# Other orders of the steps on three engines of a pipelined four-layer kernel, with operations, buffers and semaphores kept

## The chip, the cores and the metric

The kernel runs on one core of a Trainium2 chip. Its engines are TensorE (PE in the rows; its weight loads are PEld), VectorE (DVE), ScalarE (ACT), GpSimd (POOL) and SyncE (SP), which issues the DMAs. The metric is the device time of one execution in microseconds (us), the median of several runs.

## What is computed

The input is 32 sequences of 256 tokens with 128 features, in fp32. Four layers follow each other, each with a layer norm ahead and a residual sum:

```
x = x + L0_attn(layernorm(x))   # 16 heads of 64, heads' q and k normed, tanh-clamped scores, softmax
x = x + L0_ffn(layernorm(x))    # 4-head attention with one shared key/value head, then a mixture:
                                # 1 shared + 8 experts, top 2 by a softmax router
x = x + L1_attn(layernorm(x))   # one head, theta = 0.5 + 0.2 sigmoid + 0.15 tanh + 0.1 relu, softmax
x = x + L1_ffn(layernorm(x))    # mixture of 8 experts of 2 x 128 hidden features, top 2
```

## The kernel before

The 8192 tokens are cut into 16 units of 4 tiles of 128 tokens (two sequences of 256). A unit goes through two halves. Half A is the first attention (steps `a_...`), half B the other three layers (steps `f_...`, `l_...` and `m_...`, where `m_...:0,...` is the mixture of the second layer and `m_...:1,...` that of the fourth). The kernel is software-pipelined: in pass i every engine works on half B of unit i and half A of unit i+1, in one interleaved list. There are 15 such passes (unit 0 to 14 in B); ahead of them stands half A of unit 0 alone, and behind them half B of unit 15 alone.

What runs when is set by three tables of words, `PE_ORDER`, `ACT_ORDER` and `DVE_ORDER`. Each word is a step with its arguments. An engine runs its part of the steps in the order of its table; GpSimd has no table of its own and takes its steps in the order of `DVE_ORDER`. All engines are in-order: a step that waits for a semaphore holds up all that stands behind it on that engine. The tables don't change what a step waits for; the semaphores do that.

The steps that this text speaks of, with the lines that the profile shows:

- `f_turn`, `f_values`, `f_out`: PE turns the attention weights of the second layer (L690), multiplies them with the values (L703) and with the output weights (L711). VectorE's part of `f_values` ends in L1083, its part of `f_out` is L1089 and L1090. Then ScalarE's `f_norm` (L896), VectorE's `f_norm` (L1094), GpSimd's power (L502) and VectorE's `f_centre` (L1099) follow each other, before PE can turn the result in `m_turn_x:0` (L657).
- `m_router:0`: twelve small matmuls on PE (first row L525, `WH,xTh`, 128x128). They wait for the low half of the turned input, which VectorE's `m_turn_x` writes last (`xTl`, L1046). The router's answer goes over VectorE (`m_router`), ScalarE's `m_top_a` (L933), VectorE's `m_top_a`, `m_top_b`, ScalarE's `m_top_b` (L938) and VectorE's `m_top_c`, whose products of two tiles are L1209 and L1211.
- `m_up:k,s`: PE makes the gate and the value of a hidden block (six matmuls, L525, 128x512), ScalarE the tanh of the gate (L946), VectorE two products (L1218, L1224). The next `m_up` on PE waits for both products, since gate and value have one bank each. `m_down:k,e` multiplies back (PE L784, VectorE L1239).
- `a_scores:g`: PE's scores of a head pair (L592); ScalarE's step of that name is the tanh of pair g (L854) and the exponential of pair g-1 (L845). GpSimd's `a_add:g` sums the key halves of pair g (L496), and `a_values:g` on PE (L604) needs the exponential of pair g and ScalarE's `a_keep:g-1` (L867).
- `a_qk`, `a_scale`, `a_pairs`: VectorE sums the squares (L999, L1000), GpSimd takes the power -0.5 (L491, in `head_norms`), VectorE multiplies (`a_scale`, L1005), PE turns (`a_pairs`, L578), and ScalarE (L838) or VectorE (L1012) copies.
- `l_scores`, `l_theta`, `l_exp`, `l_turn`, `l_values`: the third layer, with PE's lines L728, L736 and L747, VectorE's L1123 to L1129 (`l_theta`), L1135 (`l_turn:0`), and ScalarE's L914 (`l_exp`). `l_norm2` and `l_centre2` (L1038) norm its result for the last mixture.
- `warm:where,k`: two matmuls of 128x512 of a weight with itself (L791) into a bank that nobody reads. They wait for nothing and nobody waits for them.

Of the kernel before, what the change touches and what calls it, by code (L numbers as in the profile page):

```python
# [71 lines left out]
def pieces(a, b, vector, count):  # L72
# [20 lines left out]
    a_qk:0,0,0 a_qk:0,0,1 f_turn_x a_qk:0,1,0 f_project f_scores:0 f_scores:1 warm:0,0 warm:0,2 warm:0,1  # L93
    warm:0,3 a_qk:0,1,1 f_turn:0 f_turn:1 a_v:0 f_scores:2 a_v:1 f_scores:3 a_pairs:0,0,0 f_values:0
    a_pairs:0,0,1 f_turn:2 f_turn:3 a_pairs:0,1,0 f_values:1 a_pairs:0,1,1 f_out warm:3,1 a_scores:0 a_scores:1
    warm:3,0 warm:3,3 a_scores:2 m_turn_x:0 a_values:0 m_router:0 m_up:0,0 a_scores:3 a_values:1 a_scores:4
    m_up:0,1 m_down:0,0 m_up:0,2 a_values:2 a_scores:5 a_values:3 a_scores:6 m_down:0,1 m_up:0,3 m_down:0,2
    m_up:0,4 a_values:4 a_scores:7 a_values:5 m_down:0,3 m_up:0,5 a_values:6 m_down:0,4 m_up:0,6 m_down:0,5
    m_up:0,7 a_values:7 m_down:0,6 a_turn:1 a_sums:0 m_up:0,8 m_down:0,7 a_share:0 m_down:0,8 a_out:0 a_qk:1,0,0
    a_qk:1,0,1 l_turn_x warm:1,1 a_qk:1,1,0 l_project a_qk:1,1,1 a_v:2 l_scores:0 warm:1,3 a_v:3 l_scores:1  # L100
    warm:1,6 warm:1,0 a_pairs:1,0,0 a_pairs:1,0,1 warm:1,4 l_turn:0 warm:1,2 warm:1,5 l_values:0 l_turn:1
    a_pairs:1,1,0 l_values:1 a_pairs:1,1,1 l_out warm:2,0 a_scores:8 a_scores:9 warm:2,2 a_scores:10 a_values:8
    m_turn_x:1 a_scores:11 a_values:9 m_router:1 m_up:1,0 a_scores:12 m_up:1,1 a_values:10 a_scores:13 m_up:1,2
    m_down:1,0 m_up:1,3 a_values:11 m_up:1,4 a_scores:14 a_values:12 m_up:1,5 m_down:1,1 m_up:1,6 a_scores:15
    m_up:1,7 m_down:1,2 m_up:1,8 a_values:13 m_up:1,9 m_down:1,3 m_up:1,10 m_down:1,4 m_up:1,11 a_values:14
    m_up:1,12 m_down:1,5 m_up:1,13 a_values:15 m_up:1,14 a_turn:0+ a_sums:1 m_down:1,6 a_share:1 m_up:1,15
    a_out:1 m_down:1,7
# [1234 lines left out]
```

## Time and profile before

| | us |
|---|---|
| median of three runs | 2956.11 (2956.06 to 2957.92) |
| the profiled execution, its own time | 2956.53 |
| its span, first to last instruction | 2954.7 |
| PE busy in the span | 2764.9 |
| VectorE busy | 2175.5 |
| ScalarE busy | 1483.2 |
| GpSimd busy | 831.8 |

The span is 1.8 us shorter than the execution's own time, and that execution took 0.4 us more than the median. Busy time is a mean over all stages; one pass of the pipeline is 177.10 us long, and where PE waits in it has to be read stage by stage.

### The profile page before, as it was taken

The numbers are of one execution on the slowest core, as the hardware profiler recorded it, in microseconds if no ns is written. First come the engines' busy times: TensorE is split into PE (matmuls) and PEld (weight loads), VectorE is DVE, ScalarE is ACT, GpSimd is POOL, SyncE is SP. The second block draws the span as 40 slices with busy tenths as digits, with TensorE's granted clock in tenths as the row PEclk, the third lists the DMA queues.
The fourth block names the chain that finished last, engine by engine and source line by source line (L and its number), as shares of the span: only waits on it lengthen the run. The fifth ranks groups of instructions, "written<-read, shape, count | busy, mean of one in ns | idle before, by whom it ended". The sixth has DMA issues, their size and how long they took to land.

```text
span 2954.7 us, 48419 instructions
## 1 busy us (share of the span) xinstructions
PE 2764.9 (94%) x18912; PEld 2053.2 (69%) x18912; DVE 2175.5 (74%) x5148; ACT 1483.2 (50%) x2561; POOL 831.8 (28%) x502
## 2 busy tenths in 40 slices
...
PEclk9999999999999999999999999999999999999979
...
DMA packets 19396, 19.13 MB, mean 6 GB/s; under 512 B 1121, under 2 KB 17889, under 8 KB 19041
## 3 DMA queue, kind: packets, MB, share of 16 engines
...
## 4 chain that ended last, share of the span: by engine, by line
PE 73%; DVE 14%; ACT 7%; issue 4%; POOL 3%; DMA 0%; SPq 0%; POOLq 0%; DVEq 0%; ACTq 0%
PE PS L525 29%; PE PS L784 12%; PE PS L604 8%; PE PS L592 5%; PE PS L639 4%; PE PS L578 3%; ACT arena L879 3%; PE PS L616 2%; POOL prs L502 2%; DVE xn L1038 2%; PE PS L791 2%; PE PS L657 1%; PE PS L681 1%; PE PS L703 1%; DVE arena L1082 1%
## 5 line engine op out<-in xcount | busy, mean ns | idle before, releaser
L946 ACT ACTIVATE arena<-PS 128x512 f32<-128x512 f32 x400 | 239.0, 597 | 651.5 <-PE PS L525 651.5
L1218 DVE SCALAR_TENSOR_TENSOR arena<-arena,PS 128x512 f32<-128x512 f32 x400 | 273.8, 684 | 234.3 <-ACT arena L946 233.0
L784 PEld LDWEIGHTS PS<-WF,arena 128*128 128x128 f32 x3200 | 386.2, 192 | 80.4 <-issue 69.3
L491 POOL TENSOR_TENSOR rn<-ss,half_neg 128x16 f32<-128x16 f32 x128 | 384.0, 3018 | 194.0 <-DVE ss L1000 194.0
L784 PE MATMUL PS<-WF,arena 128*128 128x128 f32 x3200 | 417.4, 280 | 14.2 <-DVE xr L1239 12.4
L525 PE MATMUL PS<-xTh,WH 128*128 128x512 f32 x864 | 380.8, 441 | 11.4 <-DVE arena L1218 10.6
L1239 DVE SCALAR_TENSOR_TENSOR xr<-PS,comb,xr 128x128 f32<-128x128 f32 x1024 | 287.6, 343 | 118.7 <-PE PS L784 118.3
L502 POOL TENSOR_TENSOR prs<-parg,half_neg 128x8 f32<-128x8 f32 (+1 forms) x64 | 74.8, 1169 | 1032.0 <-DVE parg L1104 506.9
L525 PE MATMUL PS<-xTh,WL 128*128 128x512 f32 x864 | 343.6, 398 | 0.0
L525 PE MATMUL PS<-xTl,WH 128*128 128x512 f32 x864 | 343.5, 398 | 0.0
L854 ACT ACTIVATE pT<-PS 128x1024 f32<-128x1024 f32 x256 | 258.2, 1020 | 124.1 <-PE PS L592 123.5
L496 POOL TENSOR_TENSOR arena<-pT 128x512 f32<-128x512 f32 x128 | 165.2, 1295 | 507.4 <-ACT pT L845 507.4
L592 PE MATMUL PS<-arena 64*128 64x256 f32 x2048 | 285.3, 403 | 6.6 <-ACT pT L854 3.1
L604 PE MATMUL PS<-pT,vx 128*64 128x256 f32 x2048 | 277.5, 392 | 13.3 <-ACT pT L845 8.5
L1224 DVE TENSOR_TENSOR arena<-arena,PS 128x512 f32<-128x512 f32 x400 | 274.7, 687 | 13.8
L845 ACT ACTIVATE pT<-pT 128x1024 f32<-128x1024 f32 x256 | 270.6, 1057 | 0.0
L823 ACT ACTIVATE arena<-PS 128x512 f32<-128x512 f32 x256 | 143.8, 598 | 249.9 <-PE PS L525 245.1
L592 PEld LDWEIGHTS PS<-arena 64*128 64x128 f32 x2048 | 184.7, 189 | 99.4 <-issue 63.5
L496 POOL TENSOR_TENSOR key_sums<-pT 128x512 f32<-128x512 f32 x128 | 167.3, 1307 | 281.7 <-ACT pT L845 281.7
L525 PEld LDWEIGHTS PS<-xTh,WH 128*128 128x128 f32 x864 | 164.3, 190 | 107.6 <-DVE arena L1218 49.2
L604 PEld LDWEIGHTS PS<-pT,vx 128*64 128x64 f32 x2048 | 125.3, 136 | 138.6 <-issue 62.9
L525 PEld LDWEIGHTS PS<-xTl,WH 128*128 128x128 f32 x864 | 163.7, 189 | 40.6 <-DVE xTl L1046 3.0
...
## 6 DMA issues: line engine op xcount, KB each, us to landing
...
```

The costliest lines, as they stand in the source:

```text
L491: pool.tensor_tensor(rn[:, t, heads], ss[:, t, heads], half_neg[:, 0:H], ALU.pow).then_inc(rn_ready.sem, 1)
L496: pool.tensor_tensor(key_sums[g % HP].rearrange("p (e q) -> p e q", e=2), pT[:, g % 3, :, 0, :], pT[:, g % 3, :, 1, :], ALU.add).then_inc( ...
L525: last = pe.matmul(dst, stationary, moving, start=w_part is wh and x_part is xh, stop=x_part is xl)
L592: last = pe.matmul(bank(2 * s + e)[:, kc * SEQ:kc * SEQ + SEQ], kT[rows, j, kc * P:kc * P + P], qT[rows, j, :], start=True, stop=True)
L604: last = pe.matmul(bank(A_OUT)[e * DH:e * DH + DH, 0:SEQ], vx[:, kc, 2 * j + e, :], pT[:, g % 3, e, kc, :], start=(kc == 0), stop=(kc == 1))
L784: last = pe.matmul(bank(B_ONE)[:, t * P:t * P + P], hid[:, s % 4, t * P:t * P + P], WF[:, m.down_col(s):m.down_col(s) + D], start=(j == 0) ...
L845: act.activation(v, v, ACT.Exp, scale=CLAMP * DH ** -0.5).then_inc(p_ready.sem, 1)
L854: act.activation(pT[:, g % 3].rearrange("p a b c -> p (a b c)"), banks(2 * (g % 2), 2), ACT.Tanh, scale=DH / CLAMP).then_inc(tanh_done.sem, 1)
L946: act.activation(th[:, s % 2, :], bank(B_TWO), ACT.Tanh, scale=0.5).then_inc(m.th_ready.sem, 1)
L1218: dve.scalar_tensor_tensor(gated[:, s % 2, :], th[:, s % 2, :], 1.0, bank(B_TWO), ALU.add, ALU.mult)\
L1224: dve.tensor_tensor(hid[:, s % 4, :], gated[:, s % 2, :], bank(B_TWO + 1), ALU.mult)\
L1239: last = dve.scalar_tensor_tensor(xr[:, t, :], y[:, t * P:t * P + P], comb[:, t, c:c + 1], xr[:, t, :], ALU.mult, ALU.add)
```

## The change

The three tables hold the words in another order. No function, buffer or semaphore is edited. GpSimd's order changes too, where it is taken from `DVE_ORDER`. The words are the same except for `warm`: there are 16 of them in the table of PE before, and 18 after (the group behind `l_out` grows from two to four; the others keep their counts of four, three and seven).

```diff
 PE_ORDER = """
-    warm:0,0 warm:0,2 warm:0,1 warm:0,3 a_qk:0,1,1 f_turn:0 f_turn:1 a_v:0 f_scores:2 a_v:1 f_scores:3
+    warm:0,2 warm:0,3 warm:0,0 a_qk:0,1,1 f_turn:0 warm:0,1 f_turn:1 f_scores:2 a_v:0 a_v:1 f_scores:3
...
 ACT_ORDER = """
-    m_top_a:0 m_up:0,0 a_keep:0 m_top_b:0 a_keep:1 m_up:0,1 a_scores:3 a_scores:4 a_keep:2 m_up:0,2 a_scores:5
+    a_keep:0 m_top_a:0 a_scores:3 a_keep:1 m_up:0,0 m_top_b:0 a_scores:4 m_up:0,1 a_keep:2 m_up:0,2 m_up:0,3
...
 DVE_ORDER = """
-    l_turn_x a_qk:1,0,0 a_qk:1,0,1 l_project a_qk:1,1,0 a_scale:1,0,0 a_qk:1,1,1 a_scale:1,0,1 l_theta:0
+    l_turn_x a_out:0 a_qk:1,0,0 a_qk:1,0,1 a_qk:1,1,0 a_scale:1,0,0 l_project a_qk:1,1,1 a_scale:1,0,1 l_theta:0
```

On VectorE, besides, `a_norm:1` moves ahead of `f_norm`, `m_up:0,0` ahead of `m_top_b:0`, `l_centre2` ahead of `a_norm:0`, and `a_centre:1` behind `m_down:0,3`; on GpSimd `a_norm:1` (L485) thus stands ahead of the power of `f_norm` (L502), and `a_norm:0` behind `a_add:10`.

PE between `f_out` (L711) and the first matmul of the router (the last row) of a pass, before:

```order
L711 MATMUL PS<-WF,arena 128x128 x4
L791 MATMUL PS<-WH 128x512 x2
L592 MATMUL PS<-arena 128x256 x8
L791 MATMUL PS<-WH 128x512 x4
L592 MATMUL PS<-arena 128x256 x4
L657 MATMUL PS<-ident,xn 128x128 x4
L604 MATMUL PS<-pT,vx 64x256 x4
L525 MATMUL PS<-WH,xTh 128x128
```

and after:

```order
L791 MATMUL PS<-WH 128x512 x2
L711 MATMUL PS<-WF,arena 128x128 x4
L592 MATMUL PS<-arena 128x256 x4
L791 MATMUL PS<-WH 128x512 x4
L592 MATMUL PS<-arena 128x256 x8
L657 MATMUL PS<-ident,xn 128x128 x4
L604 MATMUL PS<-pT,vx 64x256 x4
L592 MATMUL PS<-arena 128x256 x4
L525 MATMUL PS<-WH,xTh 128x128
```

One `warm` now stands ahead of `f_out`, and the scores of a fourth head pair (`a_scores:3`, L592 x4) stand between the turned input and the router.

ScalarE around the router's exponential (`m_top_a:0`, L933), before:

```order
L933 ACTIVATE arena<-arena 128x32
L946 ACTIVATE arena<-PS 128x512
L867 ACTIVATE arena<-PS 128x2x128
L938 ACTIVATE arena<-arena 128x4
L867 ACTIVATE arena<-PS 128x2x128
L946 ACTIVATE arena<-PS 128x512
L854 ACTIVATE pT<-PS 128x1024
L845 ACTIVATE pT<-pT 128x1024
```

and after:

```order
L867 ACTIVATE arena<-PS 128x2x128
L933 ACTIVATE arena<-arena 128x32
L854 ACTIVATE pT<-PS 128x1024
L845 ACTIVATE pT<-pT 128x1024
L867 ACTIVATE arena<-PS 128x2x128
L946 ACTIVATE arena<-PS 128x512
L938 ACTIVATE arena<-arena 128x4
L854 ACTIVATE pT<-PS 128x1024
L845 ACTIVATE pT<-pT 128x1024
```

The tanh and exponential of `a_scores:3` and the `a_keep` behind them now stand ahead of the first gate's tanh (L946), no longer behind the second's.

PE in the third layer, from the second pair of `l_scores` (L728) to the second `l_turn` (L736), before:

```order
L728 MATMUL PS<-arena 128x256 x2
L791 MATMUL PS<-WH 128x512 x4
L578 MATMUL PS<-ident,arena 128x128 x16
L791 MATMUL PS<-WH 128x512 x2
L736 MATMUL PS<-ident,arena 128x128 x4
L791 MATMUL PS<-WH 128x512 x4
L747 MATMUL PS<-arena,lv 128x256 x2
L736 MATMUL PS<-ident,arena 128x128 x4
```

and after, where both pairs of `l_scores` and `a_v:3` stand ahead of these rows:

```order
L791 MATMUL PS<-WH 128x512 x4
L578 MATMUL PS<-ident,arena 128x128 x8
L791 MATMUL PS<-WH 128x512 x6
L578 MATMUL PS<-ident,arena 128x128 x8
L736 MATMUL PS<-ident,arena 128x128 x4
L791 MATMUL PS<-WH 128x512 x2
L747 MATMUL PS<-arena,lv 128x256 x2
L736 MATMUL PS<-ident,arena 128x128 x4
```

Three `warm` words moved in between the two `a_pairs` (L578), which followed each other directly before.

## Rows read from the trace of the kernel before

**Rows 1.** The page: engines' busy time, and the granted clock of TensorE in 40 slices
```profile
PE 2764.9 (94%) x18912; PEld 2053.2 (69%) x18912; DVE 2175.5 (74%) x5148; ACT 1483.2 (50%) x2561; POOL 831.8 (28%) x502
...
PEclk9999999999999999999999999999999999999979
```

**Rows 2.** Stretches, one pass and three parts: length; PE, PEld, DVE, ACT, POOL busy; clock; DMA
```profile
1202.50:1379.60 177.10, 170.59 (x1184) 126.88 (x1184) 134.28 (x320) 92.47 (x160) 51.75 (x31) 1.00 0.01 4
1202.50:1249.00 46.50, 43.49 (x322) 31.21 (x322) 38.28 (x89) 28.42 (x57) 18.43 (x9) 1.00 0.03 9
1283.00:1324.00 41.00, 38.48 (x240) 30.25 (x239) 31.82 (x79) 27.07 (x45) 18.90 (x11) 1.00 0.01 4
1324.00:1379.60 55.60, 55.34 (x383) 42.01 (x383) 39.92 (x97) 20.21 (x33) 6.79 (x6) 1.00 0.01 1
```

**Rows 3.** Timeline of PE up to the router: start, length, instruction, count, [idle before, releaser]
```profile
1234.29 1.16 PE L711 MATMUL PS<-WF,arena 128*128 128x128 f32 x8 [1.30 <-DVE arena L1083]
...
1242.64 0.33 PE L525 MATMUL PS<-WH,xTh 128*128 128x128 f32 x1 [0.50 <-DVE xTl L1046]
...
1245.56 1.13 PE L592 MATMUL PS<-arena 64*128 64x256 f32 x8
1246.62 1.08 PE L604 MATMUL PS<-pT,vx 128*64 128x256 f32 x8
...
1251.14 0.51 PE L525 MATMUL PS<-xTh,WH 128*128 128x512 f32 x1
```

**Rows 4.** The page's groups: busy, mean ns of one; idle before and its releaser
```profile
L1218 DVE SCALAR_TENSOR_TENSOR arena<-arena,PS 128x512 f32<-128x512 f32 x400 | 273.8, 684 | 234.3 <-ACT arena L946 233.0
...
L854 ACT ACTIVATE pT<-PS 128x1024 f32<-128x1024 f32 x256 | 258.2, 1020 | 124.1 <-PE PS L592 123.5
...
L845 ACT ACTIVATE pT<-pT 128x1024 f32<-128x1024 f32 x256 | 270.6, 1057 | 0.0
```

**Rows 5.** Timelines: ScalarE at the router; VectorE's L1211 twice; GpSimd's add beside the second
```profile
1244.90 0.23 ACT L933 ACTIVATE arena<-arena 128x32 f32<-128x32 f32 x1 [2.07 <-DVE arena L1171]
...
1249.53 0.29 DVE L1211 TENSOR_TENSOR arena<-arena 128x32 f32<-128x32 f32 x2
...
1329.81 1.41 DVE L1211 TENSOR_TENSOR arena<-arena 128x32 f32<-128x32 f32 x2
...
1329.88 1.29 POOL L496 TENSOR_TENSOR key_sums<-pT 128x512 f32<-128x512 f32 x1 [5.53 <-ACT pT L845]
```

**Rows 6.** Timelines of the third layer's stage: PE, then VectorE
```profile
1304.36 1.09 PE L578 MATMUL PS<-ident,arena 128*128 128x128 f32 x8 [1.11 <-ACT arena L838]
...
1307.22 1.10 PE L747 MATMUL PS<-arena,lv 128*128 128x256 f32 x4
...
1317.63 1.08 PE L604 MATMUL PS<-pT,vx 128*64 128x256 f32 x8 [0.38 <-ACT pT L845]
1319.25 0.66 PE L657 MATMUL PS<-ident,xn 128*128 128x128 f32 x4 [0.53 <-DVE xn L1038]
...
1306.38 0.69 DVE L1135 COPY arena<-PS 128x512 f32<-128x512 f32 x1 [0.24 <-PE PS L736]
```

**Rows 7.** Timelines: GpSimd's powers and VectorE's scaling beside them, two passes and the start
```profile
1221.33 3.81 POOL L491 TENSOR_TENSOR rn<-ss,half_neg 128x16 f32<-128x16 f32 x1 [2.31 <-DVE ss L1000]
...
1398.43 3.81 POOL L491 TENSOR_TENSOR rn<-ss,half_neg 128x16 f32<-128x16 f32 x1 [2.31 <-DVE ss L1000]
...
1221.16 1.22 DVE L1005 TENSOR_TENSOR arena<-arena,rn 128x1024 f32<-128x1024 f32 x1
...
35.99 2.89 POOL L491 TENSOR_TENSOR rn<-ss,half_neg 128x16 f32<-128x16 f32 x1
...
36.05 1.23 DVE L1005 TENSOR_TENSOR arena<-arena,rn 128x1024 f32<-128x1024 f32 x1 [0.29 <-POOL rn L491]
```

**Rows 8.** Stretches in the last half B, as rows 2
```profile
2796.80:2800.10 3.30, 0.31 (x3) 0.31 (x4) 2.57 (x11) 0.00 (x0) 1.65 (x1) 1.00 0.27 82
2800.10:2810.40 10.30, 9.51 (x42) 7.39 (x40) 4.56 (x9) 0.97 (x2) 0.00 (x0) 0.50 0.00 0
```

More of the change, by code:

```diff
@@ L92 @@
 PE_ORDER = """
[L93 to L107, printed above, removed]
+    a_qk:0,0,0 a_qk:0,0,1 f_turn_x a_qk:0,1,0 f_project f_scores:0 f_scores:1 warm:0,2 warm:0,3 warm:0,0
@@ L123 @@
 DVE_ORDER = """
-    f_turn_x a_qk:0,0,0 f_project a_qk:0,0,1 f_scores:0 f_scores:1 a_qk:0,1,0 f_turn:0 a_scale:0,0,0
-    a_scale:0,0,1 f_turn:1 a_qk:0,1,1 a_scale:0,1,0 f_scores:2 f_scores:3 a_scale:0,1,1 f_values:0 f_turn:2
-    f_turn:3 a_pairs:0,1,0 f_values:1 a_pairs:0,1,1 a_values:0 f_out f_norm a_values:1 a_values:2 a_norm:1
-    f_centre a_values:3 a_add:0 a_add:1 m_turn_x:0 m_router:0 m_top_a:0 m_top_b:0 a_values:4 m_up:0,0 a_add:2
-    m_top_c:0 m_up:0,1 a_add:3 m_down:0,0 m_up:0,2 m_down:0,1 a_values:5 m_up:0,3 m_down:0,2 m_up:0,4 a_values:6
@@ L129 @@
-    a_add:4 a_centre:1 m_down:0,3 m_up:0,5 m_down:0,4 m_up:0,6 a_add:5 a_values:7 a_add:6 m_down:0,5 m_up:0,7
-    m_down:0,6 a_turn:1 a_sums:0 m_up:0,8 a_add:7 m_down:0,7 a_share:0 m_down:0,8 l_norm l_centre a_out:0
-    l_turn_x a_qk:1,0,0 a_qk:1,0,1 l_project a_qk:1,1,0 a_scale:1,0,0 a_qk:1,1,1 a_scale:1,0,1 l_theta:0
-    a_scale:1,1,0 l_theta:1 l_turn:0 a_scale:1,1,1 l_values:1 a_pairs:1,1,0 a_pairs:1,1,1 a_values:8 l_out
-    l_norm2 a_norm:0+ l_centre2 a_add:8 m_turn_x:1 m_router:1 m_top_a:1 m_top_b:1 m_up:1,0 m_up:1,1 m_top_c:1
@@ new lines @@
+    a_scale:0,0,1 f_turn:1 a_qk:0,1,1 f_scores:2 a_scale:0,1,0 f_scores:3 a_scale:0,1,1 f_values:0 f_turn:2
+    f_turn:3 a_pairs:0,1,0 f_values:1 a_pairs:0,1,1 a_values:0 f_out a_norm:1 a_values:1 a_values:2 f_norm
+    f_centre m_turn_x:0 a_values:3 m_router:0 a_add:0 m_top_a:0 a_values:4 a_values:5 m_up:0,0 m_top_b:0 a_add:1
+    a_values:6 m_top_c:0 m_up:0,1 m_down:0,0 m_up:0,2 m_down:0,1 a_add:2 a_add:3 a_add:4 m_up:0,3 m_down:0,2
+    m_up:0,4 m_down:0,3 a_centre:1 m_up:0,5 a_values:7 a_add:5 m_down:0,4 a_add:6 m_up:0,6 m_down:0,5 a_turn:1
@@ new lines @@
+    m_up:0,7 m_down:0,6 a_sums:0 a_add:7 m_up:0,8 m_down:0,7 a_share:0 m_down:0,8 l_norm l_centre l_turn_x
+    a_out:0 a_qk:1,0,0 a_qk:1,0,1 a_qk:1,1,0 a_scale:1,0,0 l_project a_qk:1,1,1 a_scale:1,0,1 l_theta:0
+    a_scale:1,1,0 l_theta:1 l_turn:0 a_scale:1,1,1 l_values:1 a_pairs:1,1,0 a_pairs:1,1,1 l_out l_norm2 a_add:8
+    a_values:8 a_add:9 l_centre2 a_add:10 a_values:9 a_norm:0+ m_turn_x:1 a_values:10 m_router:1 a_values:11
+    m_top_a:1 m_top_b:1 m_up:1,0 m_up:1,1 m_top_c:1 a_add:11 m_up:1,2 m_down:1,0 m_up:1,3 m_up:1,4 a_values:12
```

38 lines of the change are left out of this document (26 added, 12 removed).

## The prediction

> **What bounds the kernel now.** I read the page first: PE is busy for 2764.9 of 2954.7 us, VectorE for 2175.5, and TensorE's granted clock is full in nearly all slices [rows 1]. The reader should take from it that PE's own work is the floor and that what remains to win is PE's waiting. One pass is 177.10 us: the same power of GpSimd stands at 1221.33 and at 1398.43 [rows 7]. In a pass PE is busy for 170.59 us, so it is idle for 6.51 us [rows 2]. By stage, 46.50 - 43.49 = 3.01 us of that lie in the second layer's attention and its router, 41.00 - 38.48 = 2.52 us in the third layer, 0.26 us in the last mixture (55.60 - 55.34), and the rest of 0.72 us in between [rows 2]. Then I read PE's timeline for what ends each wait. Ahead of `f_out` it is 1.30 us, ended by VectorE's `f_values`; ahead of the router 0.50 us, ended by VectorE's `xTl` [rows 3]; in the third layer 1.11 us ahead of the second `a_pairs`, 0.38 us ahead of `a_values:8` and 0.53 us ahead of `m_turn_x:1` [rows 6]. So a pass is PE's work plus waits in two stages where a chain over VectorE, ScalarE and GpSimd is late, and `warm` words stand there as filling.
>
> No order can gain more than 6.51 us a pass, about 98 us in 15 passes. What the new order is worth is which of these waits it fills with work from elsewhere, less the new waits.
>
> **The second layer's attention: nothing.** A `warm` now fills the wait ahead of `f_out` and another that ahead of `f_turn:1`, but PE then stands idle a little later, since what ends the waits is not PE. The chain `f_values` on VectorE, `f_out` on PE and VectorE, `f_norm` on ScalarE has lost nothing. I let the stage's new order bring 0.2 us at `f_out` (the `f_scores:2` step and its exponentials stand earlier on PE and ScalarE) and take it back at `f_centre`: GpSimd now has the power of `a_norm:1` ahead of that of `f_norm`, and the latter has to wait for it. Net 0; bounds from the wait of 1.30 us [rows 3]: -0.3 to +0.3.
>
> **The router: -0.57 + 0.17.** `a_scores:3` now stands between `m_turn_x:0` and `m_router:0`. It takes 1.06 us of PE (1245.56 to 1246.62 [rows 3]), which PE has to spend anyway, and during that VectorE finishes `xTl`. So the wait of 0.50 us is gone, and with it the 0.07 us by which a step without a wait starts before the end of the one ahead (1245.56 + 1.13 - 1246.62): -0.57.
>
> ScalarE must take the scores early too, and that delays the gates. I count from the end E of the router's exponential, 1244.90 + 0.23 = 1245.13 [rows 5], which is 2.49 us after the router's start on PE. Behind it stand now tanh and exponential of `a_scores:3` (1.02 + 1.06 [rows 4], with ScalarE's overlap of 0.1 a step to E+1.9), `a_keep:1`, and the first gate's tanh to E+2.6. VectorE's two products (0.68 each, rows 4) end at E+4.1, `m_top_b` at E+4.3. Now `m_top_c` meets GpSimd's `a_add:3`: it follows the exponential in ScalarE's `a_scores:4`, so it runs from about E+4.7 to E+6.0 (1.29 us [rows 5]). What such a meeting costs is shown in the other mixture: two L1211 take 0.29 us alone and 1.41 us beside the add, and end 0.05 us after it [rows 5]. So `m_top_c` ends at E+6.5, one first product later (0.68) PE's `m_up:0,2` is free to start: E+7.2. PE's own work from the router to `m_up:0,2` was 1251.14 - 1242.64 = 8.50 us [rows 3]; it loses `a_scores:3` and gains `a_values:2` and `a_scores:5` ahead of it, so 8.50 - 1.06 + 2.1 = 9.5, which is E+7.0. The new wait is 0.17 us. Its bounds: 0 if the add misses `m_top_c`, and 0.17 + 0.65 if the add also catches the last of `m_top_b`, which ends only some 0.4 us before it. I take the middle value, as the times of the steps give it.
>
> The Trainium skill's page "SBUF — State Buffer", section "Who interferes with whom", says that a VectorE instruction with two SBUF inputs and a GpSimd instruction that reads SBUF exclude each other, and that whichever issues first holds the shared ports for its whole length. The trace agrees: 1.41 against 0.29 us [rows 5].
>
> **The first mixture: +0.1.** `a_centre:1` moves behind `m_down:0,3`, where the adds of the last two head pairs run back to back. It can be held up by one of them (1.29 us [rows 5]), and `m_up:0,5` on VectorE with it; by the same counting PE's `m_up:0,6` then waits up to 0.1 us. Bounds 0 and 0.3. The words moved otherwise here (`a_values:7`, `a_turn:1`, `a_scores:5` on ScalarE) keep 0.2 us or more between the end of what they need and PE's arrival, so they cost nothing; the cover is PE's own stream of `m_up` and `m_down`. If that cover is gone, each 0.1 us of delay is 0.1 us of the pass.
>
> **The third layer: -0.25.** The three `warm` words between the two `a_pairs` fill the wait of 1.11 us. What is late next is `l_values:0`: VectorE copies `l_turn:0` only behind both `l_theta`, and PE now arrives early and waits there for about 1.1 us. But VectorE itself had waited 0.24 us for PE's `l_turn:0` [rows 6], and that falls away, so `l_values:0` and all behind it come 0.24 us earlier (0.33 at most, as PE's copy follows closely: 1306.38 + 0.69 against 1307.22 [rows 6]). The moves of `a_out:0` and `l_project` on VectorE delay the powers by some 0.3 us, and `a_scale:1,0,0` now waits for the first of them; behind it VectorE is free again before ScalarE has the maps for `l_theta:0`. Two more `warm` words come behind `l_out`, 4 matmuls or about 1.0 us; the waits ahead of `a_values:8` and `m_turn_x:1` hold 0.38 + 0.53 = 0.91 us and the lost overlap of 2 x 0.07 [rows 6]. They are hidden, and `l_centre2`, now ahead of `a_norm:0`, ends no later. I take -0.25; bounds -0.4 and +0.7 (the warm words uncovered).
>
> **The last mixture: 0.** PE has 0.26 us of idle time there [rows 2]. ScalarE takes `a_scores:12` to `15` later, behind one or two more gates; their users stand 1 us or more further on, except `m_up:1,5`, which is left with about 0.2 us. Bounds 0 and +0.2.
>
> **The sum.** -0.57 + 0.17 + 0.10 - 0.25 = -0.55 us a pass, in 15 passes -8.3 us. Half A of unit 0 has the same work in nearly the same order. In half B of unit 15 the `warm` words stand in waits; I put 0 for it, with 4 us to either side, as the clock changes there [rows 8]. The profiled execution took 2956.53 us by its own time, 0.4 above the median of 2956.11. So 2956.5 - 8.3 = 2948.2, and on the median's base 2948.
>
> **The rivals.**
>
> *Nothing is left, 2956.* The new waits take back the rest: the add catches `m_top_b` (+0.65), or the two `warm` words are on the path (+0.5 to 1.0). The change does not quite do what it says, as it adds 4 matmuls to each pass; were both words uncovered, they alone would cost 1.0 x 15 = 15 us. Against it: the waits that cover them are in the rows.
>
> *More, 2940.* The add misses `m_top_c`, the first stage keeps its 0.2 us, `l_values:0` comes 0.33 earlier: -0.57 - 0.2 - 0.33, or -1.1 a pass, 16 us.
>
> *Slower, 2968: the powers and the scaling lock each other out in the third layer.* `a_scale:1,0,0` on VectorE is now released by the end of a power, at the moment when GpSimd starts the next. If VectorE gets the ports first, the power is stretched, as beside L1005 at 1221.16: 3.81 us, 0.9 more than its usual 2.89 [rows 7]. The next `a_scale` then waits for that power and does the same again. Three such steps make `l_theta:1` late by 1.6 us or so, and `a_pairs:1,1,0` by 1.15 on PE instead of 0.24 early: +0.8 a pass, +12 us. It decides at whether VectorE starts before GpSimd has read. At 1221.16 VectorE was 0.17 us ahead; at 36.05 it was released in just this way, 0.06 us behind GpSimd, and the power took 2.89 us all the same [rows 7]. That speaks against it.
>
> *Slower, over 3000: the clock.* Behind the bunched `warm` words PE waits at `l_values:0` and then has only turns and small matmuls until the word behind `l_out`. In the last half B the clock stood at its lower level, 0.50 or 1.2 GHz, for 10.30 us, after a stretch in which PE was busy for 0.31 of 3.30 us [rows 8]. If this happened in every pass, half of 9.51 us of PE's work, some 4 us, would be added to each, 60 us in all. PE is never that idle in a pass: the clock is 1.00 in all parts of one, with the wait of 1.30 us in them [rows 2, 3].
>
> **How the numbers follow.** The forecast case, 2941 to 2950, has 0.50; more than that 0.10; nothing left, 0.26; the lock 0.08; the clock 0.03, and 0.03 for another new wait of 0.4 us or more a pass. A measurement of this kernel can tell about 0.2% from no change, or 5.9 us. Faster than 2950.2: 0.50 + 0.10 = 0.60; within, 0.26; slower than 2962: 0.14. The range leaves out the clock, half of the lock and some of the largest gain: 2936 to 2966.
>
> **What would show it.** Right: a pass of about 176.5 us; no idle time ahead of the router's first matmul; `m_up:0,2` behind it with a short wait for VectorE; an `m_top_c:0` stretched to about 2.2 us beside an add; the 1.11 us ahead of `a_pairs` gone and about 1.1 us ahead of L747 in its place; powers of 2.9 us in the third layer; the clock at 1.00 in all passes. Wrong: powers of 3.8 us there, a wait over 0.3 us anywhere among `m_up` and `m_down`, or a clock under 1.00 in a pass.

## The result, and the profile after

The changed kernel takes 2951.39 us (median of 20 runs, 2946.55 to 2956.27) against 2955.96 us for the kernel before (20 runs, 2951.57 to 2959.51): a ratio of 0.9983, with a 95% interval of 0.9977 to 0.999. That is 4.6 us less, where 8 us less had been forecast. The time lies in the forecast range of 2936 to 2966 us, but so does the time before, so that says little. It is 1.4 us above the forecast case (2941 to 2950 us): the gain is 0.17%, in the band within 0.2% of no change, which had been given 0.26, and its interval of 0.10 to 0.23% reaches just beyond that band, into the one that had 0.60.

The profiled execution has a span of 2949.9 us and took 2951.68 us, so it can stand for the median. Its page answers [rows 1]:

```profile
PE 2782.7 (94%) x18976; PEld 2064.4 (70%) x18976; DVE 2194.7 (74%) x5148; ACT 1482.0 (50%) x2561; POOL 815.1 (28%) x502
...
PEclk9899999999999999999999999999999999999989
```

PE is busy for 17.8 us more than before, in a span that is 4.8 us shorter: the two more `warm` words of each pass count as work (two kernels below that differ by these words alone, `e1_norm_back` and `e7_two_words_less`, differ by 0.96 us of PE's busy time in a pass). So the busy time tells nothing of the gain here, and the length of a pass is what to read. A pass is counted from the first matmul of `a_qk:0,0,0` to the same matmul of the next unit. The same stretches as in [rows 2] (columns: stretch, length, busy time of PE, PEld, DVE, ACT, POOL, granted clock, DMA):

```profile
1205.63:1382.40 176.77, 171.81 (x1188) 127.56 (x1188) 135.51 (x320) 92.41 (x160) 50.64 (x31) 1.00 0.01 4
1205.63:1252.13 46.50, 44.29 (x327) 31.45 (x328) 37.22 (x86) 30.94 (x60) 18.72 (x10) 1.00 0.03 10
1285.80:1326.80 41.00, 39.21 (x242) 30.50 (x242) 32.18 (x76) 27.13 (x45) 18.33 (x10) 1.00 0.01 4
1326.80:1382.40 55.60, 55.35 (x385) 42.22 (x384) 39.16 (x98) 19.96 (x33) 7.22 (x7) 1.00 0.00 1
```

PE's idle time in a pass fell from 6.51 to 4.96 us, by 1.55, but its busy time rose by 1.22 us. Only 0.34 us of a pass is left as gain (177.10 to 176.76, median of the steady passes), and 15 passes of that are 5.1 us, which is the measured gain within its interval. The clock is 1.00 in all four stretches; in the 15 passes it stands at 0.50 only near the start of the first, for 3.4 us from 147.4 us on.

What lies outside the 13 passes from unit 2 to unit 15 took 652.1 us before and 651.9 us after (span less the 13 passes). In the traces of all kernels below this remainder lies between 645.9 and 654.0 us, and it goes with the clock, which changes in the prologue and in the last half B [rows 8]: outside these passes the clock stands at 0.50 for 55 us in the trace with 645.9 us, for 65 us in those with 648 to 651, and for 66 to 80 us in those with more. So two medians of such kernels can stand 2 or 3 us away from what their passes say, while nearly all passes of one trace agree within 0.1 us.

Where the 0.34 us come from is seen by laying the starts of PE's steps beside each other, each counted from the pass's first matmul (medians of ten passes of each trace):

| step on PE | before, us | after, us | earlier (-) or later (+) | since the line above |
|---|---|---|---|---|
| `m_turn_x:0` | 37.90 | 37.94 | +0.04 | +0.04 |
| `m_up:0,3` | 55.25 | 54.97 | -0.28 | -0.32 |
| `l_turn_x` | 87.01 | 86.61 | -0.40 | -0.12 |
| `l_values:0` | 104.65 | 104.02 | -0.63 | -0.23 |
| `a_values:8` | 115.06 | 114.44 | -0.62 | +0.01 |
| `m_router:1` | 119.34 | 119.27 | -0.07 | +0.55 |
| the next pass | 177.10 | 176.76 | -0.34 | -0.27 |

The change had won 0.62 us at `a_values:8`, more than the forecast. Between there and the second router nearly all of it was lost. The timeline of the changed kernel, PE first, then VectorE, then GpSimd (columns: start, length, instruction, count, idle time before and what ended it):

```profile
1237.39 1.16 PE L711 MATMUL PS<-WF,arena 128*128 128x128 f32 x8 [0.83 <-DVE arena L1083]
...
1245.26 1.13 PE L592 MATMUL PS<-arena 64*128 64x256 f32 x8
1246.32 0.33 PE L525 MATMUL PS<-WH,xTh 128*128 128x128 f32 x1
...
1306.76 1.09 PE L578 MATMUL PS<-ident,arena 128*128 128x128 f32 x8
...
1309.72 1.10 PE L747 MATMUL PS<-arena,lv 128*128 128x256 f32 x4 [0.89 <-DVE arena L1135]
...
1320.14 1.08 PE L604 MATMUL PS<-pT,vx 128*64 128x256 f32 x8
...
1321.82 0.66 PE L657 MATMUL PS<-ident,xn 128*128 128x128 f32 x4
...
1323.47 1.08 PE L604 MATMUL PS<-pT,vx 128*64 128x256 f32 x8
1324.97 0.33 PE L525 MATMUL PS<-WH,xTh 128*128 128x128 f32 x1 [0.41 <-DVE xTl L1046]
...
1253.80 1.28 DVE L1211 TENSOR_TENSOR arena<-arena 128x32 f32<-128x32 f32 x2
...
1319.62 2.15 DVE L1038 TENSOR_SCALAR xn<-xr,mv,prs 128x128 f32<-128x128 f32 x4 [1.12 <-POOL prs L502]
...
1322.54 1.06 DVE L978 TENSOR_SCALAR parg_a<-mv_a 128x2 f32<-128x2 f32 x1
...
1324.22 0.69 DVE L1046 TENSOR_TENSOR xTl<-PS,xTh 128x512 fp32r<-128x512 f32 x1
...
1253.64 1.29 POOL L496 TENSOR_TENSOR key_sums<-pT 128x512 f32<-128x512 f32 x1 [1.59 <-ACT pT L845]
...
1296.11 11.51 POOL L491 TENSOR_TENSOR rn<-ss,half_neg 128x16 f32<-128x16 f32 x4 [3.19 <-DVE ss L1000]
...
1322.30 1.27 POOL L496 TENSOR_TENSOR key_sums<-pT 128x512 f32<-128x512 f32 x1 [0.87 <-ACT pT L845]
```

Read from the top, the first router starts right behind the scores, without the 0.50 us of [rows 3]. The second `a_pairs` starts without the 1.11 us of [rows 6], and 0.89 us stand ahead of L747 instead. The waits of 0.38 and 0.53 us ahead of `a_values:8` and `m_turn_x:1` are filled. But the second router now waits 0.41 us for VectorE's `xTl`. The VectorE rows say why: L978, the last instruction of `a_norm:0`, works on two numbers a partition and takes 1.06 us, from 1322.54 to 1323.60. GpSimd's `a_add:9` runs from 1322.30 to 1323.57. In the kernel before, `a_norm:0` stood ahead of `l_centre2`, no add ran then, and the router came without a wait:

```profile
1321.91 0.33 PE L525 MATMUL PS<-WH,xTh 128*128 128x128 f32 x1
...
1316.76 0.17 DVE L978 TENSOR_SCALAR parg_a<-mv_a 128x2 f32<-128x2 f32 x1
```

L978 took 0.17 us there. The theory after the result is therefore: the orders won 0.6 us and more in the stages that the prediction named, and one move, `a_norm:0` behind `l_centre2`, gave 0.5 us of it back, by putting a tiny VectorE instruction beside a GpSimd add. Its rivals: PE only waits there because it now comes earlier; or the two more `warm` words are what costs.

### The profile page after: what moved, and what is told of

It reads as the page before. It is cut to its first block, busy times and chain, and to the rows that moved or that the text cites. A ratio compares the mean times of both kernels' runs of the same rounds, so it can differ in the third digit from the quotient of the medians.

```text
span 2949.9 us, 48563 instructions
## 1 busy us (share of the span) xinstructions
PE 2782.7 (94%) x18976; PEld 2064.4 (70%) x18976; DVE 2194.7 (74%) x5148; ACT 1482.0 (50%) x2561; POOL 815.1 (28%) x502
## 4 chain that ended last, share of the span: by engine, by line
PE 68%; DVE 22%; POOL 5%; issue 3%; ACT 2%; DMA 0%; SPq 0%; POOLq 0%; DVEq 0%; ACTq 0%
PE PS L525 26%; PE PS L784 11%; PE PS L604 8%; PE PS L592 5%; PE PS L639 4%; PE PS L578 3%; POOL rn L491 2%; PE PS L703 2%; DVE ss L999 2%; DVE arena L1005 2%; PE PS L616 2%; POOL prs L502 2%; DVE xn L1038 2%; PE PS L690 2%; PE PS L681 1%
## 5 line engine op out<-in xcount | busy, mean ns | idle before, releaser
L946 ACT ACTIVATE arena<-PS 128x512 f32<-128x512 f32 x400 | 239.7, 599 | 723.0 <-PE PS L525 720.9
L1218 DVE SCALAR_TENSOR_TENSOR arena<-arena,PS 128x512 f32<-128x512 f32 x400 | 273.5, 684 | 231.3 <-ACT arena L946 230.0
L491 POOL TENSOR_TENSOR rn<-ss,half_neg 128x16 f32<-128x16 f32 x128 | 370.5, 2912 | 195.2 <-DVE ss L1000 195.2
L854 ACT ACTIVATE pT<-PS 128x1024 f32<-128x1024 f32 x256 | 258.0, 1019 | 94.9 <-PE PS L592 93.4
L502 POOL TENSOR_TENSOR prs<-parg,half_neg 128x8 f32<-128x8 f32 (+1 forms) x64 | 74.9, 1170 | 820.2 <-DVE parg L1104 493.2
L592 PE MATMUL PS<-arena 64*128 64x256 f32 x2048 | 289.2, 404 | 9.6 <-ACT pT L854 5.1
L592 PEld LDWEIGHTS PS<-arena 64*128 64x128 f32 x2048 | 184.5, 188 | 103.5 <-issue 61.3
```

Of the source, the lines that this page charges most:

```text
L491: pool.tensor_tensor(rn[:, t, heads], ss[:, t, heads], half_neg[:, 0:H], ALU.pow).then_inc(rn_ready.sem, 1)
L592: last = pe.matmul(bank(2 * s + e)[:, kc * SEQ:kc * SEQ + SEQ], kT[rows, j, kc * P:kc * P + P], qT[rows, j, :], start=True, stop=True)
L854: act.activation(pT[:, g % 3].rearrange("p a b c -> p (a b c)"), banks(2 * (g % 2), 2), ACT.Tanh, scale=DH / CLAMP).then_inc(tanh_done.sem, 1)
L946: act.activation(th[:, s % 2, :], bank(B_TWO), ACT.Tanh, scale=0.5).then_inc(m.th_ready.sem, 1)
L1218: dve.scalar_tensor_tensor(gated[:, s % 2, :], th[:, s % 2, :], 1.0, bank(B_TWO), ALU.add, ALU.mult)\
```

## The experiments

Ratios are to the kernel before, run beside each, with 95% intervals. The pass is the median of eleven passes of the trace.

| kernel | pass, us | median, us | ratio (interval) |
|---|---|---|---|
| before | 177.10 | 2955.58 to 2957.65 | |
| changed | 176.76 | 2951.39 | 0.9983 (0.9977 to 0.999) |
| `e1_norm_back` | 176.25 | 2944.93 | 0.996 (0.9947 to 0.9972) |
| `e2_norm_late` | 177.40 | 2959.01 | 1.0005 (0.9996 to 1.0014) |
| `e3_router_only` | 177.17 | 2958.99 | 1.0007 (0.9999 to 1.0016) |
| `e4_third_only` | 176.87 | 2952.22 | 0.9988 (0.9979 to 0.9996) |
| `e5_router_keep` | 176.77 | 2954.84 | 0.9997 (0.9988 to 1.0006) |
| `e6_last_mixture` | 176.92 | 2953.01 | 0.9988 (0.9979 to 0.9997) |
| `e7_two_words_less` | 176.21 | 2942.49 | 0.995 (0.9936 to 0.9963) |
| `e8_add_later` | 176.50 | 2946.58 | 0.997 (0.9959 to 0.9982) |
| `e9_adds_apart` | 175.60 | 2934.96 | 0.993 (0.9917 to 0.9944) |
| `e10_two_small` | 176.03 | 2942.69 | 0.9956 (0.9943 to 0.997) |
| `e11_together` | 175.43 | 2934.13 | 0.9923 (0.991 to 0.9937) |

### The move of `a_norm:0`, undone in the changed kernel and made alone in the one before

```diff
 DVE_ORDER, changed kernel -> e1_norm_back
-    l_norm2 a_add:8 a_values:8 a_add:9 l_centre2 a_add:10 a_values:9 a_norm:0+ m_turn_x:1
+    l_norm2 a_norm:0+ a_add:8 a_values:8 a_add:9 l_centre2 a_add:10 a_values:9 m_turn_x:1
```

> The changed kernel with one move undone: VectorE's a_norm:0 (the statistics L966) stands again ahead of l_centre2, and GpSimd's power of a_norm:0 ahead of a_add:8. Theory: in the changed kernel a_norm:0 meets GpSimd's a_add:9, takes 1.91 us instead of 1.02, makes m_turn_x:1 late on VectorE, and TensorE waits 0.41 us ahead of m_router:1. With the move undone that wait goes: a pass of 176.3 us (176.76 - 0.45), some 7 us under the changed kernel, about 2944 to 2946. Rival: the wait is there because TensorE arrives earlier, or because of the two more warm words, and the place of a_norm:0 doesn't matter: a pass of 176.76, about 2951.

The pass is 176.25 us, 0.51 less, and the time 2944.93 us, 6.5 less than that of the changed kernel. In the timeline (its line numbers are one lower) PE's second router starts directly behind `a_values:9`, and VectorE's last instruction of `a_norm:0` is short again:

```profile
1320.24 1.08 PE L603 MATMUL PS<-pT,vx 128*64 128x256 f32 x8
1321.26 0.33 PE L524 MATMUL PS<-WH,xTh 128*128 128x128 f32 x1
...
1316.10 0.17 DVE L977 TENSOR_SCALAR parg_a<-mv_a 128x2 f32<-128x2 f32 x1
```

The theory holds: the rival would have left 176.76.

```diff
 DVE_ORDER, kernel before -> e2_norm_late
-    l_norm2 a_norm:0+ l_centre2 a_add:8 m_turn_x:1 ... m_top_c:1 a_add:9 a_centre:0+ m_up:1,2 a_add:10
+    l_norm2 a_add:8 a_add:9 l_centre2 a_add:10 a_norm:0+ m_turn_x:1 ... m_top_c:1 a_centre:0+ m_up:1,2
```

> The kernel before with that one move alone: a_norm:0 behind l_centre2 on VectorE, and behind a_add:8 to a_add:10 on GpSimd. Theory: a_norm:0 runs into a_add:9 (1.27 us), m_turn_x:1 ends on VectorE 0.8 us later than before; 0.5 us of that are covered, since TensorE comes to m_router:1 only 0.5 us after the turned input is there. A pass of 177.4 to 177.5 us instead of 177.10, 5 us slower in all. Rival: it costs nothing by itself, 177.10.

The `a_add` words are GpSimd's alone, so on each of the two engines only `a_norm:0` changes its place. The pass is 177.40 us, 0.30 more than before, which is what was expected; 15 such passes are 4.5 us. The median is 3 us over that of the kernel before, with an interval that holds no change, so here it is the trace that decides. The add catches a shorter part of L978 (line 977 here):

```profile
1324.76 0.66 PE L656 MATMUL PS<-ident,xn 128*128 128x128 f32 x4 [0.62 <-DVE xn L1037]
...
1327.61 0.33 PE L524 MATMUL PS<-WH,xTh 128*128 128x128 f32 x1
...
1325.48 0.75 DVE L977 TENSOR_SCALAR parg_a<-mv_a 128x2 f32<-128x2 f32 x1
...
1324.94 1.27 POOL L495 TENSOR_TENSOR key_sums<-pT 128x512 f32<-128x512 f32 x1 [0.58 <-ACT pT L844]
```

PE's `a_values:9` starts at 1326.41 and takes 1.08 us, so the router at 1327.61 waits for 0.12 us, where a step without a wait starts 0.07 us ahead of that end. That is 0.19 of the 0.30 us. Nearly all of the rest stands ahead of `m_turn_x:1`, whose wait for L1038 is 0.62 us where it was 0.53 [rows 6]: L1038 takes 2.15 us here for 2.08 before. The move alone costs 0.30 us in the kernel before and 0.51 in the changed one: there PE comes earlier and the add catches more of L978 (1.06 us against 0.75). The first rival thus has a share in the size, but the cause is the move.

### The router's stage alone

```diff
 kernel before -> e3_router_only (PE_ORDER from m_turn_x:0, ACT_ORDER from m_top_a:0, DVE_ORDER)
-    m_router:0 m_up:0,0 a_scores:3 a_values:1 a_scores:4 m_up:0,1 m_down:0,0 m_up:0,2 a_values:2 a_scores:5 a_values:3
+    a_scores:3 m_router:0 a_values:1 m_up:0,0 a_scores:4 a_values:2 a_scores:5 m_up:0,1 m_down:0,0 m_up:0,2 a_values:3
...
-    m_top_a:0 m_up:0,0 a_keep:0 m_top_b:0 a_keep:1 m_up:0,1 a_scores:3 a_scores:4 a_keep:2 m_up:0,2 a_scores:5
-    m_up:0,3 a_keep:3 a_scores:6 m_up:0,4 a_keep:4
+    a_keep:0 m_top_a:0 a_scores:3 a_keep:1 m_up:0,0 m_top_b:0 a_scores:4 m_up:0,1 a_keep:2 m_up:0,2 m_up:0,3
+    a_keep:3 a_scores:5 a_scores:6 m_up:0,4 a_keep:4
...
-    m_top_b:0 a_values:4 m_up:0,0
+    a_values:4 m_up:0,0 m_top_b:0
```

> The kernel before with the changed order of the first router's stage alone: on TensorE from m_turn_x:0 to m_down:0,1, on ScalarE from m_top_a:0 to a_scores:6, on VectorE m_up:0,0 ahead of m_top_b:0. Theory: the 0.50 us ahead of m_router:0 go, some 0.1 us comes back ahead of m_up:0,2 because m_top_c:0 meets an add of GpSimd (2.1 us long), and 0.1 to 0.15 is lost where other steps follow each other: a pass of 176.8 us, 4 to 5 us faster. Rival: what is won here is waited out again in the third layer, whose chains over VectorE end late anyway: a pass of 177.1 and no gain.

The length is near the rival's, but not for its reason. PE's `m_up:0,3` starts 0.29 us earlier, as in the changed kernel, and yet the pass is 177.17 us. The gain is not lost in the third layer: it goes right away, ahead of `a_values:5` (line numbers are three lower here; L864 is `a_keep`, L943 the gate's tanh):

```profile
1269.50 1.08 PE L601 MATMUL PS<-pT,vx 128*64 128x256 f32 x8 [0.29 <-ACT arena L864]
...
1268.46 0.62 ACT L943 ACTIVATE arena<-PS 128x512 f32<-128x512 f32 x1
1268.94 0.41 ACT L864 ACTIVATE arena<-PS 128x256 f32<-128x256 f32 x1
```

`a_keep:4` (1268.94 to 1269.35) stands behind the tanh of `m_up:0,4`. The changed kernel has the two the other way round, in a place that this experiment did not take over.

```diff
 ACT_ORDER, e3_router_only -> e5_router_keep
-    a_scores:6 m_up:0,4 a_keep:4
+    a_scores:6 a_keep:4 m_up:0,4
```

> The kernel before with the first router's stage of the changed one (as in the run with that stage alone) and one word more: on ScalarE a_keep:4 ahead of the gate's tanh of m_up:0,4, as in the changed kernel. In the run without it the 0.31 us won at the router were lost again in a wait of 0.30 us ahead of a_values:5, which needs a_keep:4, and that stood behind a tanh that ScalarE had to wait for. Theory: with the word moved that wait goes and the gain stays: a pass of 176.8 us, 4 to 5 us faster than before. Rival: the gain is taken back further down whatever ScalarE does, since the third layer is bound by VectorE: 177.1.

With that one word the pass is 176.77 us, 0.33 less than before, and nothing of it is taken back. The median is 2.8 us below that of the kernel before, where 5 us were expected; its interval leaves the sign open. In its profiled execution what lies outside the 13 passes was 1.4 us longer than in that of the kernel before (653.5 against 652.0 us), so the passes decide: the router's stage is worth 0.33 us of a pass, and it needs ScalarE's words as much as PE's.

### The third layer alone

```diff
 PE_ORDER, kernel before -> e4_third_only (DVE_ORDER from a_out:0 to l_out as in the changed kernel)
-    l_scores:0 warm:1,3 a_v:3 l_scores:1 warm:1,6 warm:1,0 a_pairs:1,0,0 a_pairs:1,0,1 warm:1,4 l_turn:0
-    warm:1,2 warm:1,5 l_values:0
+    l_scores:0 l_scores:1 a_v:3 warm:1,3 warm:1,2 a_pairs:1,0,0 warm:1,4 warm:1,5 warm:1,6 a_pairs:1,0,1 l_turn:0
+    warm:1,7 l_values:0
```

> The kernel before with the changed order of the third layer alone: on TensorE from l_turn_x to l_out (three warm words between the two a_pairs), on VectorE from a_out:0 to l_out; the group behind l_out keeps its two words. Theory: the 1.11 us ahead of a_pairs:1,0,1 are filled, the wait moves to l_values:0 (0.9 us), and only the 0.2 us by which VectorE's copy of l_turn:0 no longer waits for TensorE are won: a pass of 176.9 us, 3 us faster. Rival: the filling only moves the wait: a pass of 177.1.

The pass is 176.87 us, 0.23 less, and the time 0.12% less. The wait has moved as expected (L745 is `l_values`, line numbers two lower):

```profile
1307.94 1.09 PE L576 MATMUL PS<-ident,arena 128*128 128x128 f32 x8
...
1310.91 1.10 PE L745 MATMUL PS<-arena,lv 128*128 128x256 f32 x4 [0.89 <-DVE arena L1133]
```

Of 1.11 us of waiting that was filled, 0.89 came back one step later; only the rest was on the path.

### The last mixture alone

```diff
 DVE_ORDER, kernel before -> e6_last_mixture
-    m_up:1,8 m_down:1,2 m_up:1,9
+    m_down:1,2 m_up:1,8 m_up:1,9
...
-    a_share:1 a_add:15 m_down:1,6
+    m_down:1,6 a_share:1 a_add:15
```

> The kernel before with two moves on VectorE alone: in the last mixture m_down:1,2 ahead of m_up:1,8, and m_down:1,6 ahead of a_share:1. Theory: TensorE's m_down:1,3 and m_up:1,10 came 0.2 us late before because the bank of m_down:1,2 was read out late; with the moves a pass is 0.2 us shorter, 176.9 us, 3 us in all. Rival: the 0.2 us of the changed kernel there come from ScalarE's order of a_scores:12 to 15, and this run gives 177.1.

The pass is 176.92 us, 0.18 less, and the time 0.12% less. Counted from the second router to the next pass, as in the table of steps, it is 0.25 us less (57.51 for 57.76); 0.07 of that come back elsewhere, as `f_scores:0` starts 0.10 us later behind the pass's first matmul, in this kernel as in the changed one. The rows of the kernel before, and then those of this one:

```profile
1352.62 2.02 PE L784 MATMUL PS<-WF,arena 128*128 128x128 f32 x16
...
1351.35 1.12 DVE L1239 SCALAR_TENSOR_TENSOR xr<-PS,comb,xr 128x128 f32<-128x128 f32 x4
```

```profile
1351.61 1.95 PE L784 MATMUL PS<-WF,arena 128*128 128x128 f32 x16
...
1347.80 1.13 DVE L1239 SCALAR_TENSOR_TENSOR xr<-PS,comb,xr 128x128 f32<-128x128 f32 x4 [0.44 <-PE PS L784]
```

Before, VectorE read `m_down:1,2` out of its bank until 1352.47, and PE's `m_down:1,3` began at 1352.62. With the moves VectorE starts to read the bank 3.8 us ahead of `m_down:1,3` and is done 2.7 us ahead of it. The profile prints no idle time for the first case: the matmul ahead ends at 1352.67 (1352.27 + 0.40, its modelled end), 0.05 us after the start of `m_down:1,3`. With the moves it ends at 1351.78 (1351.38 + 0.40), 0.17 us after. A wait of 0.1 us is thus not seen as idle time, only as an overlap that is too small.

### The two more `warm` words

```diff
 PE_ORDER, e1_norm_back -> e7_two_words_less
-    warm:2,3 warm:2,0 a_scores:10 a_values:8 warm:2,2 m_turn_x:1
+    warm:2,3 a_scores:10 a_values:8 m_turn_x:1
```

> The changed kernel with a_norm:0 back ahead of l_centre2 (pass 176.25 us), and without the two warm words that were added behind l_out (16 words, as in the kernel before). Theory of the prediction: the two words only fill waits (0.38 us ahead of a_values:8, 0.53 us ahead of m_turn_x:1, and lost overlap), so a pass stays at 176.2 to 176.3 us. Rival: they lie in part on the path, and a pass is 0.3 to 1.0 us shorter without them.

The pass is 176.21 us, 0.04 less, so the words are hidden but for that. What they filled stands there again, for the same releasers as in [rows 6], and the router starts behind `a_values:9` as with them:

```profile
1315.18 1.08 PE L604 MATMUL PS<-pT,vx 128*64 128x256 f32 x8 [0.38 <-ACT pT L845]
1316.80 0.66 PE L657 MATMUL PS<-ident,xn 128*128 128x128 f32 x4 [0.54 <-DVE xn L1038]
...
1318.45 1.08 PE L604 MATMUL PS<-pT,vx 128*64 128x256 f32 x8
1319.46 0.33 PE L525 MATMUL PS<-WH,xTh 128*128 128x128 f32 x1
```

The second rival falls with this run: four matmuls more or less in a pass change nothing that counts.

### Keeping the adds away from VectorE's small instructions

`l_centre2` (L1038) takes 2.15 us in the changed kernel and 2.08 in the one before, and `a_add:8` runs beside it. So the next run put VectorE's `a_norm:0` behind `l_centre2`. GpSimd's power of `a_norm:0`, which in `e1_norm_back` stands ahead of that add, then waits for it, and holds the add back until VectorE is done.

```diff
 e1_norm_back -> e8_add_later (DVE_ORDER, PE_ORDER)
-    l_norm2 a_norm:0+ a_add:8 a_values:8 a_add:9 l_centre2 a_add:10 a_values:9 m_turn_x:1
+    l_norm2 l_centre2 a_norm:0+ a_add:8 a_values:8 a_add:9 a_add:10 a_values:9 m_turn_x:1
...
-    a_values:8 warm:2,2 m_turn_x:1
+    a_values:8 m_turn_x:1
```

> The changed kernel with a_norm:0 directly behind l_centre2 on VectorE and, on GpSimd, its power ahead of a_add:8, so that this add starts only when both are done; and without the one warm word between a_values:8 and m_turn_x:1. Theory: l_centre2 took 2.15 us instead of 1.12 because a_add:8 ran beside it; without that overlap it ends 1 us earlier, the wait ahead of m_turn_x:1 (0.53 us in the kernel before, filled by a word since) goes, and so a pass is about 175.7 us, 0.5 under the 176.25 of the run with a_norm:0 ahead. Rival: the adds are late in their turn, and ScalarE waits for them: a pass of 176.3 us or more.

The first half of the theory came and the second did not: PE is 0.59 us earlier at the second router, but the pass is 176.50 us, longer than with `a_norm:0` ahead.

```profile
1325.17 0.51 PE L525 MATMUL PS<-xTh,WH 128*128 128x512 f32 x1 [1.15 <-DVE arena L1218]
...
1319.94 1.03 ACT L854 ACTIVATE pT<-PS 128x1024 f32<-128x1024 f32 x1 [1.31 <-POOL key_sums L496]
...
1315.75 1.12 DVE L1038 TENSOR_SCALAR xn<-xr,mv,prs 128x128 f32<-128x128 f32 x4 [1.12 <-POOL prs L502]
...
1317.63 0.17 DVE L978 TENSOR_SCALAR parg_a<-mv_a 128x2 f32<-128x2 f32 x1
...
1322.23 1.06 DVE L1189 TENSOR_TENSOR arena<-arena 128x4 f32<-128x4 f32 x1
...
1321.98 1.29 POOL L496 TENSOR_TENSOR key_sums<-pT 128x512 f32<-128x512 f32 x1 [0.93 <-ACT pT L845]
```

L1038 is down to 1.12 us, so beside the add it had lost a microsecond. `a_norm:0` stands behind `l_centre2` here as in the changed kernel, but without an add beside it L978 takes 0.17 us, and the second router comes 1.14 us earlier in the pass than there (118.13 us for 119.27): so with L1038 and L978 both free of the adds the place of `a_norm:0` behind `l_centre2` costs nothing; what had cost time there was the add beside it. But now VectorE reaches L1189 of `m_top_a:1`, four numbers a partition, 0.25 us after `a_add:10` has started, and is held until 1323.29, 0.02 us after the add's end at 1323.27. The gates come late, and `m_up:1,1` waits 1.15 us. The lock has only been moved to the next small instruction. The rival, whose length this is, has a part in it: ScalarE does wait for the late adds, 1.31 us ahead of the tanh of `a_scores:11` (L854), and so the exponential behind it, and `a_add:10` behind that, come just when VectorE has L1189. What makes PE wait is the lock; the first gate's tanh ends 1.5 us before VectorE gets to its product. ScalarE's exponential sets when `a_add:10` can start, so it was moved:

```diff
 ACT_ORDER, e8_add_later -> e9_adds_apart
-    a_scores:11 m_up:1,0 a_keep:9 m_top_b:1
+    m_up:1,0 a_scores:11 a_keep:9 m_top_b:1
```

> The kernel in which l_centre2 and a_norm:0 stand ahead of a_add:8 on GpSimd (pass 176.50 us), with one word moved on ScalarE: a_scores:11 behind the tanh of m_up:1,0, so that GpSimd's a_add:10 can start only some 3 us later. Theory: in that kernel TensorE came to m_router:1 0.59 us earlier, but VectorE's m_top_a:1 then fell beside a_add:10, took 2.30 us instead of 1.42 and made TensorE wait 1.15 us ahead of m_up:1,1. With the add later the 0.59 us stay won: m_top_a:1 1.4 us, a pass of 175.7 us, about 2936. Rival: the wait ahead of m_up:1,1 has another cause, or the exponential, now late, makes a_values:10 wait: 176.3 us or more.

The pass is 175.60 us and the time 2934.96 us, as expected, and ScalarE no longer waits for an add. The add now falls behind `m_top_a:1` and `m_top_b:1`, and the wait ahead of `m_up:1,1` is back to 0.25 us:

```profile
1316.57 0.50 PE L525 MATMUL PS<-xTh,WH 128*128 128x512 f32 x1 [0.25 <-DVE arena L1218]
...
1314.53 0.17 DVE L1189 TENSOR_TENSOR arena<-arena 128x4 f32<-128x4 f32 x1
...
1317.12 1.29 POOL L496 TENSOR_TENSOR key_sums<-pT 128x512 f32<-128x512 f32 x1 [3.77 <-ACT pT L845]
```

### Two small terms of the prediction, and all in one

```diff
 e1_norm_back -> e10_two_small (ACT_ORDER, DVE_ORDER)
-    m_top_b:0 a_scores:4 m_up:0,1 a_keep:2 m_up:0,2
+    m_top_b:0 a_keep:2 m_up:0,1 a_scores:4 m_up:0,2
...
-    f_out a_norm:1 a_values:1 a_values:2 f_norm f_centre
+    f_out f_norm a_norm:1 a_values:1 a_values:2 f_centre
```

> The changed kernel with a_norm:0 back ahead of l_centre2 (pass 176.25 us), and two moves that lie far apart in the pass. On ScalarE the gate's tanh of m_up:0,1 and a_keep:2 ahead of a_scores:4, so that a_add:3 starts only after m_top_c:0. On VectorE and GpSimd f_norm ahead of a_norm:1, as in the kernel before. Theory by the prediction's terms: m_top_c:0 takes 1.1 us instead of 2.1 and the 0.09 us that TensorE lost ahead of m_up:0,2 are won; the turned input of the first mixture comes 0.04 us or up to 0.2 us earlier: a pass of 176.0 to 176.15 us. Rival: TensorE is not late there for m_top_c:0 but for its own work, and nothing is won: 176.25.

The pass is 176.03 us, 0.22 less. Laid beside `e1_norm_back` step by step, PE is 0.09 us earlier from `m_turn_x:0` on (`f_norm` ahead of `a_norm:1`), and 0.16 us from `m_up:0,2` on, so the lock at `m_top_c:0` had cost 0.07 to 0.08 us. The add now starts 3 us after the products of two tiles:

```profile
1247.62 0.29 DVE L1211 TENSOR_TENSOR arena<-arena 128x32 f32<-128x32 f32 x2
...
1251.44 0.69 DVE L1218 SCALAR_TENSOR_TENSOR arena<-arena,PS 128x512 f32<-128x512 f32 x1 [0.37 <-ACT arena L946]
...
1250.89 1.28 POOL L496 TENSOR_TENSOR key_sums<-pT 128x512 f32<-128x512 f32 x1 [5.04 <-ACT pT L845]
```

> The two kernels ahead of this in one: a_scores:11 behind the tanh of m_up:1,0, l_centre2 and a_norm:0 ahead of a_add:8 on GpSimd, one warm word less, and the two small moves. The parts lie in different stages, so the theory adds them: a pass of about 175.5 us and 2933 to 2936 us, faster than the kernel before and than the changed one. Rival: an add moved out of one stage meets VectorE in the next, and it is 176.2 or more.

The parts add up: a pass of 175.43 us, and 2934.13 us, 0.9923 of the time before (0.991 to 0.9937), the fastest kernel of these, though its interval overlaps that of `e9_adds_apart`. Its steady pass:

```profile
1198.00:1373.43 175.43, 170.92 (x1186) 127.33 (x1186) 132.74 (x320) 92.29 (x160) 50.72 (x31) 1.00 0.01 4
```

PE's idle time is down to 4.51 us of a pass. The gain over the changed kernel, 1.33 us a pass, comes from five moves, and four of them only keep a GpSimd instruction away from a VectorE one or behind the one that counts.

## Why the prediction was right, and where it was wrong

**What bounds the kernel** was read rightly: the gain is PE's waiting less what comes back one step later, stage by stage, and nothing else.

**The second layer's attention, net 0.** Measured +0.04. The give and take was smaller than the 0.2 us put down: -0.05 at `f_out` and +0.09 from GpSimd's power of `a_norm:1` ahead of that of `f_norm`, which `e10_two_small` took out again.

**The router, -0.57 + 0.17.** Measured -0.32 in the changed kernel and -0.33 in `e5_router_keep`. The wait is gone, `m_top_c:0` meets the add and takes 2.12 us where about 2.2 had been forecast, and the wait that follows is 0.07 to 0.09 us instead of 0.17. What the sum had not got is 0.15 us where steps meet other neighbours: the step behind the router starts 1.49 us after it instead of 1.40, and the one behind `m_up:0,0` 1.59 instead of 1.53.

**The first mixture, +0.1.** Measured -0.12 from `m_up:0,3` to `l_turn_x`. `a_centre:1` was indeed held up by the adds (1.55 us for 0.60 before), but nobody waited for it. Which of the other moves there brought the 0.1 us was not tried.

**The third layer, -0.25.** The filled wait gave -0.23, in the changed kernel and alone, and 0.89 us stand ahead of `l_values:0` where about 1.1 had been forecast. The two more words are hidden, as `e7_two_words_less` shows. The step that failed is the last of this part: "`l_centre2`, now ahead of `a_norm:0`, ends no later". That is nearly so (2.15 against 2.08 us), but it stopped at `l_centre2`. It did not ask where `a_norm:0` itself now falls, and what stands behind it on VectorE: `m_turn_x:1`, for which PE's second router waits. The counting that priced `m_top_c:0` would have priced it too. This one unasked question cost 0.5 us a pass (0.51 by `e1_norm_back`), or 7 us in all.

**The last mixture, 0, with bounds of 0 and +0.2.** Measured -0.27, outside the bounds. VectorE's two moves alone give -0.25 by the same count (`e6_last_mixture`), so ScalarE's order has next to no part in it. The part had looked at ScalarE's moves only and had taken 0.26 us of idle time as all that could be won, though waits of 0.1 us don't show as idle time.

**The sum, -0.55 a pass**, came out at -0.34. The loss of 0.55 ahead of the second router was not in it, and neither were 0.22 us of the first mixture (-0.12 for +0.10) and the 0.27 of the last; the other stages gave 0.15 less than put down. That the loss and the two gains nearly cancelled is luck, and it is why the time lies so near the forecast. Without the loss the pass would be 176.25 us, 0.85 less than before, between the forecast case and the case of "more".

**The rivals.** The powers of the third layer take 11.51 us for four, 2.88 each, so the lock between them and `a_scale` did not come; the price of 3.81 us [rows 7] does not arise there. The one power of each pass that took 3.81 us before is shorter too: in the changed kernel none between 320 and 2600 us takes more than 2.91. PE won nothing by that, as `m_turn_x:0` behind it comes 0.04 us later. The clock is 1.00 in all passes but the first, where it is 0.50 for 3.4 us; the rival of the clock needed that in every pass. "Nothing is left" had named the wrong locks, but it had the kind of thing that happened: new waits from an add that catches a VectorE instruction. And "another new wait of 0.4 us or more a pass", which had been given 0.03, is there, 0.41 us ahead of the second router; the time did not go above 2962 us only because the other moves had won more than that.
